# A perceiver layer on one core: the keys of two chunks projected together from split operands, half a pair per loop step

## What was changed

**Keys.** ScalarE casts the key weights as a whole (`wk_hi`) behind the query split; GpSimd subtracts (`wk_lo`). The context is loaded two chunks at a time (`ctx_odd` for the odd one, `ctx_s` for the even one) and split side by side into `pair_hi` and `pair_lo`, 256 columns wide for each quarter. `key_terms(t, half, n)` makes one term for one half of the 512 outputs, for both chunks. The first half goes to bank `pk` and is made in the odd step, the second to `pv` in the even step. The keys land in `kt_pair` through `pair_keys`, two operations on VectorE in the even step. Chunk 0 keeps its fp32 keys.

```diff
+            def key_terms(t, half, n):
...
+                w, c = ((wk_hi, pair_hi), (wk_lo, pair_hi), (wk_hi, pair_lo))[n]
+                for g in range(2):
+                    at = (2 * half + g) * P
+                    for k in range(KC):
+                        ins = mm((pk, pv)[half][:, g * 2 * P:(g + 1) * 2 * P], w[:, k, at:at + P], c[:, k],
```

**The steps.** The loop goes over pairs, with an odd and an even step. The step t=0 makes the keys of a whole pair; the last two steps make none. On TensorE:

```diff
+            def odd_chunk(t):
+
+                v_project(t + 1, 0, 0)
+                v_project(t + 1, 1, 0)
+                turn_values(t)
+                v_project(t + 1, 2, 0)
+                v_project(t + 1, 3, 0)
                 turn_probs(t, 0)
-                v_project(t + 1, 1)
+                key_terms(t + 2, 0, 0)
                 turn_probs(t, 1)
-                v_project(t + 1, 2)
+                key_terms(t + 2, 0, 1)
                 turn_probs(t, 2)
                 turn_probs(t, 3)
-                v_project(t + 1, 3)
-                scores(t + 1)
-                if at_end:
-                    turn_batch(1, 0)
-                values(t)
+                key_terms(t + 2, 0, 2)
+                scores(t + 1, 0)
+                values(t, 1)
+
+            def even_chunk(t):
+
+                key_terms(t + 1, 1, 0)
+                key_terms(t + 1, 1, 1)
+                turn_values(t)
+                key_terms(t + 1, 1, 2)
+                turn_probs(t, 0)
+                v_project(t + 1, 0, 1)
+                turn_probs(t, 1)
+                v_project(t + 1, 1, 1)
+                v_project(t + 1, 2, 1)
+                turn_probs(t, 2)
+                turn_probs(t, 3)
+                v_project(t + 1, 3, 1)
+                scores(t + 1, 1)
+                values(t, 0)
```

```diff
+            pool.wait_ge(att_hi_ok, WK_HI)
+            pool.wait_ge(k_mm, 1)
+            g.tensor_tensor(wk_lo[:], wk_s, wk_hi[:], ALU.subtract).then_inc(wk_lo_ok, 1)
+            pool.wait_ge(att_hi_ok, att_hi(1))
+            pool.wait_ge(att_lo_ok, att_lo(0))
+            g.tensor_tensor(w_lo[:, 3], sv_s, w_hi[:, 3], ALU.subtract).then_inc(att_lo_ok, 1)
...
+            def keep_even(t):
...
+                g.tensor_tensor(own_hi, pair_hi[:, :, P:2 * P], ones[:].unsqueeze(1).broadcast_to([P, KC, P]), ALU.mult).then_inc(own_ok, 1)
+                g.tensor_copy(own_lo, pair_lo[:, :, P:2 * P]).then_inc(own_ok, 1)
+
+            stage_queries(1)
+            keep_even(2)
+            with pool.Fori(1, prev, 2) as t:
+                stage_queries(t + 1)
+                stage_queries(t + 2)
+                keep_even(t + 3)
```

**The last two steps.** `reciprocals` is done for batch 0 ahead of the step `prev` and for batch 1 in it; `attended` of both is on GpSimd; the output products of batch 0 (`cross_terms`) stand between the transposes of `prev`; `cross_output(0)` stands ahead of the maxima of `last`:

```diff
+            cross_output(0)
             nm = running(neg_max, last)
             maximum(last, nm, 0)
-            transposed(1, 0)
-            dve.wait_ge(pv_mm, last)
-            v_evacuate(last)
+            transposed(1, 1)
             maximum(last, nm, 1)
             moved_maxima(last, nm)
-            transposed(1, 1)
-            cross_output(0)
+            dve.wait_ge(pv_mm, last)
```

More of the change, by code:

```diff
@@ L46, in sem, with under @@
             return ctx.enter_context(nc.semaphore(name))
+        def under(name, shape, dt, before=None):
+            with ExitStack() as held:
+                if before is not None:
+                    held.enter_context(nc.sbuf_tensor(f"below_{name}", before, F32))
+                return held.enter_context(nc.sbuf_tensor(name, shape, dt))
+        wk_lo = under("wk_lo", [P, KC, D], F32R, [P, KC, D])
         att_w = sb("att_w", [P, 8, KC, D])
@@ L338, in _ @@
             sp.wait_ge(rows_out, 16)
-            with sp.Fori(1, last) as t:
+            prev = chunk_before_last(sp)
+            with sp.Fori(1, prev, 2) as t:
+                sp.wait_ge(ctx_lo_ok, t + 2)
+                load_chunk(t + 2, ctx_odd)
+                load_chunk(t + 3, ctx_s[:])
                 load_bias(t)
-                sp.wait_ge(k_mm, t + 1)
-                sp.wait_ge(ctx_lo_ok, t + 1)
-                load_chunk(t + 1)
+                load_bias(t + 1)
+            load_bias(prev)
             load_bias(last)
@@ L1046, in _ @@
             part_split(2, 3, 4)
-            with dve.Fori(1, prev) as t:
-                chunk(t, t - 1)
-            chunk(prev, prev - 1, at_end=True)
+            with dve.Fori(1, prev, 2) as t:
+                odd_chunk(t)
+                even_chunk(t + 1)
+            dve.wait_ge(total_ok, prev)
+            reciprocals(0, 1)
+            nm = running(neg_max, prev)
+            maximum(prev, nm, 0)
+            maximum(prev, nm, 1)
+            dve.wait_ge(pv_mm, prev)
+            v_evacuate(prev, 1)
@@ L1051, in cross_output @@
+            moved_maxima(prev, nm)
+            add_values(prev - 1, prev)
+            dve.wait_ge(summed, prev)
+            reciprocals(1, 2)
+            transposed(1, 0)
+            turned_probs(prev, 0)
+            v_evacuate(last, 0)
+            turned_probs(prev, 1)
+            rescale(prev, running(state, prev))
+            turned_probs(prev, 2)
+            add_sums(prev)
             def cross_output(b):
@@ new lines, in v_project @@
+            def v_project(t, k, odd):
+                hi, lo = ((own_hi, own_lo), (pair_hi[:, :, 0:P], pair_lo[:, :, 0:P]))[odd]
+                if k == 0:
+                    if isinstance(t, int) and t == 0:
+                        pe.wait_ge(ctx_lo_ok, 1)
+                    else:
+                        pe.wait_ge(k_out, t + 1)
+                        if not odd:
+                            pe.wait_ge(own_ok, t)
+                for i, (c, w) in enumerate(((hi, w_hi), (hi, w_lo), (lo, w_hi))):
+                    ins = mm((pv, pk)[odd][:], c[:, k], w[:, 1, k], start=k == 0 and i == 0,
+                             stop=k == KC - 1 and i == 2, skip_group_check=True)
@@ L1452, in _, with scores @@
             prev = chunk_before_last(pe)
[L1454 removed]
+            def scores(t, odd):
                 pe.wait_ge(bias_in, t * 64 + 64)
+                keys = kt_pair[:, 1 - odd]
                 if isinstance(t, int) and t == 0:
                     pe.wait_ge(q_first, KC)
+                    keys = kt_s
                 else:
                     pe.wait_ge(q_staged, t)
[L1461 removed]
+                pe.wait_ge(k_out, t + 1 + odd)
                 if not isinstance(t, int) or t > 0:
@@ L1480, in turn_probs, with values @@
                 ins.then_inc(pt_mm, 1)
-            def values(t, at_end=False):
+            def values(t, odd, at_end=False):
                 pe.wait_ge(v_out, t + 1)
@@ L1573, in _ @@
             turn_batch(2, 0)
-            values(last, at_end=True)
+            values(last, 0, at_end=True)
             turn_batch(1, 2)
```

393 lines of the change are left out of this document (241 added, 152 removed).

## The computation

```python
q = (tgt @ Wq_w.T + Wq_b).reshape(b, sq, 16, 32)
kv = (mem @ Wkv_w.T + Wkv_b).reshape(b, sk, 2, 16, 32)
k, v = (kv[:, :, 0], kv[:, :, 1])
scores = einsum('bthd,bshd->bhts', q, k * scale) + attn_bias[:, None, None, :]
scores = scores + where(memory_key_padding_mask, 0.0, -inf)[:, None, None, :]
ctx = einsum('bhts,bshd->bthd', softmax(scores), v)
out = ctx.reshape(b, sq, 512) @ out_w.T + out_b
```

## Baseline

| | us |
|---|---|
| Median of three runs (lowest, highest) | 451.87 (451.61, 452.07) |
| The profiled execution's own time | 452.33 |
| Its span in the profile | 450.6 |
| PE, DVE, ACT, POOL busy | 436.0, 367.7, 302.6, 97.4 |
| Start, until the first `values` | 0 to 41.06 |
| Chunk loop, eight steps | 41.06 to 129.9 |
| Steps `prev` and `last`, until `values(last)` | 129.9 to 153.32 |
| Self-attention, gate and experts | 153.32 to 450.6 |

### Profiler output for the unedited kernel

How to read it: one execution, slowest core, us unless ns; L and a number is a source line. 1 busy time by engine, 2 the same in 40 slices (tenths; PEclk the granted TensorE clock), 3 DMA queues, 4 the chain that set the end, 5 groups by cost and what they waited for, 6 DMA issues and landing times.

```text
span 450.6 us, 9911 instructions
## 1 busy us (share of the span) xinstructions
PE 436.0 (97%) x3439; PEld 360.1 (80%) x3441; DVE 367.7 (82%) x512; ACT 302.6 (67%) x624; POOL 97.4 (22%) x128
## 2 busy tenths in 40 slices
PE   7999999999998999999999999999999999999995
PEld 3888888888887779878777787878788787878795
DVE  6889777777779876868878989888989898998872
ACT  4647666666666643667375878778777878787852
POOL 7100000000000128300143340505050331505002
PEclk9999999999999999999999999999999999999999
DMA  7981000000000921610000599999999999999102
GB/s 258 388 298 25 25 24 24 24 24 24 24 26 15 334 93 76 236 47 3 1 0 1 203 387 386 387 387 387 379 319 335 337 331 356 321 351 307 46 1 93
DMA packets 43105, 82.02 MB, mean 182 GB/s; under 512 B 2632, under 2 KB 3784, under 8 KB 43080
## 3 DMA queue, kind: packets, MB, share of 16 engines
q1 hardware_dynamic: 41816, 81.09, 51.0%
q10 hardware_dynamic: 1264, 0.59, 0.5%
HBM read 80.57 MB, written 1.10 MB: 181 GB/s over the span
## 4 chain that ended last, share of the span: by engine, by line
PE 87%; DVE 7%; DMA 2%; issue 1%; ACT 1%; SPq 0%; DVEq 0%; POOL 0%
PE po L1796 19%; PE pk L1796 12%; PE pv L1796 10%; PE pk L1370 8%; PE pv L1380 6%; PE ps L1399 5%; PE ps L1479 3%; PE pv L1399 3%; PE po L1822 3%; PE ps L1524 3%; PE po L1492 2%; PE ps L1472 2%; PE po L1399 2%; DMA ctx_s<-in_ctx_t 2%; PE pk L1399 1%
## 5 line engine op out<-in xcount | busy, mean ns | idle before, releaser
L1306 DVE TENSOR_TENSOR w_lo<-att_w,w_hi 128x2048 fp32r<-128x2048 f32 x60 | 138.0, 2309 | 21.3 <-ACT w_hi L755 21.3
L755 ACT CAST w_hi<-att_w 128x2048 fp32r<-128x2048 f32 x60 | 115.0, 1917 | 15.5 <-PE po L1796 15.5
L534 ACT ACTIVATE big_a<-ps,negm 128x128 f32<-128x128 f32 x176 | 62.2, 395 | 0.0
L1796 PE MATMUL po<-w_hi,ht_hi 128*128 128x512 f32 (+1 forms) x128 | 50.0, 391 | 0.0
L1796 PE MATMUL po<-w_hi,ht_lo 128*128 128x512 f32 (+1 forms) x128 | 48.7, 380 | 0.0
L1796 PE MATMUL po<-w_lo,ht_hi 128*128 128x512 f32 (+1 forms) x128 | 48.6, 380 | 0.0
L1370 PE MATMUL pk<-ctx_s,att_w 128*128 128x128 f32 x352 | 42.1, 278 | 0.2 <-DMA ctx_s<-in_ctx_t 0.2
L1370 PEld LDWEIGHTS pk<-ctx_s,att_w 128*128 128x128 f32 x352 | 40.2, 192 | 2.2 <-issue 2.1
L534 ACT ACTIVATION_READ_ACCUMULATOR big_a<-ps,negm 128x1 f32 x176 | 41.2, 234 | 0.0
L958 DVE TENSOR_REDUCE mc<-ps 128x8 f32<-128x1024 f32 x22 | 26.9, 1221 | 10.0 <-PE ps L1472 9.9
L441 POOL COPY q_now<-qk 128x512 f32 x10 | 6.2, 615 | 111.5 <-PE ps L1472 111.5
(11 more groups left out here) (381 smaller groups left out, 1029.4 us busy)
## 6 DMA issues: line engine op xcount, KB each, us to landing
att_w<-in_w SPq DMA_DIRECT2D x64, 1024.0 KB, 7.6
ctx_s<-in_ctx_t SPq DMA_DIRECT2D x11, 256.0 KB, 2.7
x_s<-in_x SPq DMA_DIRECT2D x4, 256.0 KB, 3.6
att_w<-in_wk SPq DMA_DIRECT2D x1, 1024.0 KB, 7.7
att_w<-in_wq SPq DMA_DIRECT2D x1, 1024.0 KB, 10.1
att_w<-in_wv SPq DMA_DIRECT2D x1, 1024.0 KB, 12.3
att_w<-in_sv SPq DMA_DIRECT2D x1, 1024.0 KB, 14.9
att_w<-in_wo SPq DMA_DIRECT2D x1, 1024.0 KB, 14.9
```

What stands on the lines that cost most here:

```text
L534: ins = a.activation(big_a[:, h], ps[:, c, g * P:(g + 1) * P], ACT.Exp, bias=negm[:, h:h + 1], accum_out=sums[:, h:h + 1])
L755: a.copy(w_hi[:, i % SLOTS], att_w[:, i]).then_inc(hi_ok, 1)
L1306: v.tensor_tensor(w_lo[:, i % SLOTS], att_w[:, i], w_hi[:, i % SLOTS], ALU.subtract).then_inc(lo_ok, 1)
L1796: ins = mm(dst, l, r, start=start and i == 0, stop=i == len(terms) - 1, skip_group_check=True)
```

## Timing with the edit

The edit cost 0.52% of the run time.

| | before | after |
|---|---|---|
| Median, us (lowest, highest; 5 runs each) | 451.92 (451.61, 453.03) | 454.43 (454.26, 454.76) |
| Profiled execution's own time (span) | 452.33 (450.6) | 454.45 (452.7) |
| Until the first bias | 28.40 | 31.37 |
| First bias to `values(0)` | 12.66 | 15.83 |
| Loop, eight steps | 88.86 | 84.15 |

The ratio is 1.0052, with an interval of 1.0037 to 1.0066: the change made the kernel half a percent slower. By stretches of the profiled executions it is +2.97 + 3.17 − 4.71 + 0.39 + 0.28 = +2.1 us, the difference of the spans. (The median differs by 2.5, since the profiled execution before lay 0.4 above its median.)

A forecast was written before the change was run, and what follows sets the result against it. The prediction took the loop to be bound by TensorE, with the softmax next. Its terms, 4.65 − 4.74 + 0.7 = +0.6 us, gave 452.9 against the profiled 452.33, or 452.5 us on the median; range 448.5 to 454.5.

The forecast's parts named there:

- likeliest case: Whole kernel: GpSimd and VectorE meet at the start and in the loop; 452.5 us, range 451.2 to 453.6, chance 0.58.
- The same: Whole kernel: a time of 451.0 to 452.8 us, not told from no change; chance 0.37.
- slower: Whole kernel: the outcome slower than 451.0 to 452.8 us; chance 0.28.
- rival D: Even loop steps: GpSimd keeps its place through both `keep_even` operations, `negm` 1.15 late; 454.7 us, chance 0.14.
- Key products: TensorE, loop: 48 products of 256 columns a pair at 0.119 us, 5.7 for 7.54; 0.92 us less a step.
- Loop: Eight steps: odd 10.27 us, even 10.77 with `negm` held up by `keep_even`; 4.7 us gained, bounds 2.5 to 6.3.
- Start, first bias: Start: GpSimd's `wk_lo`, taken as 4.2 us, delays VectorE's additions; first bias from 28.40 to 31.1, 2.7 us lost.
- Start, step t=0: First bias to `values(0)`: a pair's keys, 5.7 for 3.77, add 1.93 us; `values(0)` at 45.7, 4.65 later.
- Last two steps: Kernel's end: `values(prev)` at S+12.7, `values(last)` at S+24.3, 23.4 before; 0.7 us lost (gain 0.3 to loss 1.0).
- The sum: Whole kernel: start 4.65 lost, loop 4.74 gained, last two steps 0.7 lost; +0.6 us, 452.5 on the median.
- B: Start and loop: no meeting decides anything, VectorE's additions go first and `negm` isn't held up; 447.8 us, chance 0.12.
- C: Meeting in one place only: in the loop alone 449.4 us, at the start alone 450.9; chance 0.16.

The follow-up runs named there:

- keep: Changed kernel with one wait added: GpSimd's `keep_even` waits for the first `negm` of the step; median 454.21 us, ratio to before 1.0050.
- sv alone: Changed kernel with VectorE making the rest of `sv` in pieces again, GpSimd's `wk_lo` still early; median 454.13 us, ratio to before 1.0038.
- the doubled product: Changed kernel with `keep_even`'s product made twice in a row on GpSimd, first into unused columns; median 455.23 us, ratio to before 1.0061.
- both: Changed kernel with `wk_lo` after VectorE's value-weight split, rest of `sv` on VectorE, and `keep_even` waiting for `negm`; 450.89 us, 0.9966 of before.
- all four: Changed kernel with later `wk_lo`, `sv` on VectorE, `keep_even` behind `negm`, `cross_output(0)` behind both maxima, `transposed(1, 0)` earlier; 447.05 us, 0.9884 of before.
- fill: Changed kernel with nine useless 512-column products on TensorE in its wait ahead of the first bias; median 453.60 us, ratio to before 1.0029.

## Review

### Why the prediction was right or wrong

- **Direction and size.** 452.5 was forecast, 454.43 measured, inside the range of 448.5 to 454.5 but at its end, and outside the likeliest case's own 451.2 to 453.6. "The same" was the likeliest single outcome (0.37); "slower" had 0.28. That the range holds the result is luck: its upper end was drawn for rival D, which the runs refute, and not for the low clock.
- **Key products** were forecast at 0.119 each and took 0.120, so this term was right. The formula of the Trainium skill for an isolated product ("TensorE: Matmul & The Clock Gate", Back-to-back issue gap) gives an estimate of 0.109 us; in this stream, with its weight loads, the trace shows a tenth more.
- **Loop.** The odd step was forecast at 10.27 and took 10.35; the even one at 10.77 and took 10.70, with `negm` late in it, and 10.39 without the meeting (10.37 forecast). The loop gained 4.71, 4.74 forecast: right in mechanism and size. The chain that ended last runs through `negm` and the exponents in the even step, and through TensorE alone in the odd one, so VectorE's other work limits neither. The Trainium skill ("SBUF — State Buffer", Who interferes with whom) says that the operation that issues first blocks the other for its whole length; the trace agrees even for an operation as small as 128x8 (0.65 in place of 0.17 us).
- **Start, first bias.** 31.1 was forecast, 31.37 measured. The mechanism was right; `wk_lo` took 4.88, at the upper bound of 4.9 and not the 4.2 that I took.
- **Start, step t=0: this step failed.** I put `values(0)` at 45.7, which is 14.6 behind the bias: the lost cover of VectorE's work was counted as 2.7 us of delay and nothing more, and what TensorE's wait does to its clock was put at nothing without a reason. It took 15.83. TensorE idles 2.07 us and comes back at the low clock; with the full clock the stretch takes 14.82 in the same kernel and 14.81 with the wait filled, so 1.0 us is the clock's. The other 0.2 is a sum of two errors of mine: I left out that the first `keep_even` meets `negm` in this step too (0.5), and without that and the low clock it takes 14.30 (runs keep and sv alone), 0.3 less than I forecast.
- **Last two steps.** +0.7 was forecast; by its own terms, 24.3 − 23.4, it should have been +0.9. It was +0.39 in the profiled execution, for two errors that partly cancel. `values(prev)` came 13.5 behind the loop, not 12.7, mostly as the four transposes of batch 1 stand between the scores and it (`values(prev)` starts 1.80 behind the bias in place of 1.22); the last step then took 10.3 in place of 11.6. What I did not see there either is the clock: where it falls behind the wait for `tr_lo`, the stretch takes 25.28 (the same kernel), 1.5 more.
- **Behind them** I had nothing; 0.2 to 0.4 us more is there in every version of the change, and its cause stays open.
- **The sum without the low clock.** The two executions of the changed kernel with a clock of 0.999 lie 0.7 and 1.1 above the median of before on that chip, 452.4. The sum said +0.6, which is near, in part by luck: the meeting in the step t=0 was left out, and the errors of the last two steps go the other way. The rest of the loss is the low clock, at one of two places, in most executions.
- **Rivals.** D's time (454.7) is near the measured one, but its mechanism is refuted by the doubled product. B and C are refuted: both meetings happen. Their sums also hold 1.55 us for a start without the meeting, a term that is not worked out; the keys of the pair alone were put at 1.93, and the runs both and all four show 2.3 and 2.5 (`values(0)` at 43.31 and 43.53 against 41.06). No rival had the clock.

What stays open: what decides, at waits of 1.8 to 2.2 us, in which executions the clock falls; no run here tells. The run fill left the wait in the step `prev` as it was (1.84), and yet only one of its nine executions has a clock below 0.998.

### What to carry to other kernels

Work that is moved to an idle engine isn't free if it shares a port with a busy one: look for what the busy engine does at that moment, and put the moved work behind a wait that lets the critical operation go first (one such wait shortened the loop by 1.2 us here, another brought the first bias 2.2 us nearer to the first query product). When a sum contains a new wait of TensorE, add a possible price of its clock behind the wait (1.0 to 1.5 us here), or fill the wait. A shorter loop shows in the time only when the stretches around it are put in order too: here the loop gained 4.7 us, and the stretches outside it lost 6.8.

### What the hardware showed that was not expected

- Behind a wait of TensorE of about 2 us the granted clock was at its lower level in some executions and not in others of the same kernel: after 2.07 us in the first run of the changed kernel (0.50 from 33 to 34 us), not after 2.06 us in the second (1.00 from 32 to 36 us); it cost 1.0 us at the start and 1.2 to 1.5 in the step `prev`.
- With useless products on TensorE in such a wait the clock stayed full in most executions (eight of nine with the wait at the start filled, five of five with the one at the end). The stretch behind the first wait was 1.0 us shorter than at the low clock, and the median with the second filled 1.3 lower.
- Between two GpSimd operations in a row a waiting VectorE operation gets its turn (`negm` ends 0.02 us behind the first, while the second takes its 1.29 as ever).
